# Decays made by ScalarE token by token, and all turns and fractions ahead of the coefficient sets, in a state-space and attention tower on 8 cores

**Profiler page.** One profiled execution on the slowest core, in us unless ns is written; L12 is line 12 of the kernel. 1 busy time (PEld: TensorE's weight loads), 2 busy tenths in 40 slices (PEclk: granted clock), 3 DMA queues, 4 the chain that ended last, 5 costly groups with the idle time before them and its releaser, 6 DMA issues.

```text
span 209.4 us, 3448 instructions; the slowest of 8 cores (205.4 to 209.4 us)
## 1 busy us (share of the span) xinstructions
PE 156.0 (74%) x1312; PEld 128.9 (62%) x1312; DVE 146.9 (70%) x275; ACT 91.5 (44%) x155; POOL 121.7 (58%) x115
## 2 busy tenths in 40 slices
PE   0091077005947889889999984999999799999983
PEld 0091076005946878889999983976553557688730
DVE  5599999930466862696645699676559898936762
ACT  5678933397364423765602420422551623111440
POOL 4693999409999995199982791044249526601100
PEclk9997559655699999999999996699999999999985
DMA  4883000000000000015674898540480000000014
GB/s 79 224 271 132 3 0 3 0 2 0 3 0 0 3 3 0 3 42 199 221 225 123 203 232 168 122 185 0 96 205 0 3 0 0 3 0 0 2 41 161
DMA packets 8736, 15.49 MB, mean 74 GB/s; under 512 B 3024, under 2 KB 4304, under 8 KB 8720
## 3 DMA queue, kind: packets, MB, share of 16 engines
q1 hardware_dynamic: 8720, 15.27, 26.5%
HBM read 11.08 MB, written 1.05 MB: 58 GB/s over the span
## 4 chain that ended last, share of the span: by engine, by line
PE 50%; POOL 21%; DVE 10%; issue 8%; DMA 4%; ACT 4%; SPq 1%; DVEq 0%; POOLq 0%; ACTq 0%
POOL e_re L464 4%; POOL dec L451 4%; PE bank L1123 4%; POOL e_im L466 4%; POOL e_re L463 4%; DMA wkv<-w_kv 4%; PE bank L1270 4%; PE bank L1272 4%; PE bank L1271 4%; PE bank L1115 3%; PE bank L1147 3%; PE bank L1148 3%; PE bank L1149 3%; POOL e_im L468 3%; PE bank L1190 2%
## 5 line engine op out<-in xcount | busy, mean ns | idle before, releaser
L1093 PE MATMUL bank<-g_re,e_re 64*128 64x128 f32 (+1 forms) x256 | 29.1, 305 | 31.9 <-ACT x_t L585 14.4
L370 POOL TENSOR_TENSOR w_lo<-raw,w_hi 128x1024 fp32r<-128x1024 f32 x16 | 38.4, 2426 | 19.5 <-ACT w_hi L621 19.5
L1093 PEld LDWEIGHTS bank<-g_re,e_re 64*128 64x128 f32 x256 | 22.8, 213 | 33.3 <-issue 25.9
L1093 PE MATMUL bank<-g_im,e_im 64*128 64x128 f32 (+1 forms) x256 | 27.9, 296 | 0.0
L1093 PEld LDWEIGHTS bank<-g_im,e_im 64*128 64x128 f32 x256 | 22.7, 213 | 0.0
L835 DVE BATCH_NORM_STATS2 bst<-bank 128x6 f32<-128x512 f32 x20 | 12.8, 687 | 9.4 <-PE bank L1115 8.6
L1147 PE MATMUL bank<-xt_hi,w_hi 128*128 128x256 f32 x64 | 18.9, 296 | 0.0
L621 ACT ACTIVATE w_hi<-raw 128x1024 fp32r<-128x1024 f32 x16 | 16.5, 1053 | 5.4 <-DMA raw<-w_q 5.4
L813 DVE TENSOR_TENSOR g_re<-bank,k_re 128x480 f32<-128x480 f32 (+1 forms) x11 | 7.0, 638 | 16.7 <-PE bank L1093 16.7
L513 POOL TENSOR_SCALAR_AFFINE_SELECT p_t<-p_t 128x1024 f32<-128x1024 f32 x8 | 8.7, 1092 | 16.8 <-ACT p_t L673 16.8
L1148 PE MATMUL bank<-xt_lo,w_hi 128*128 128x256 f32 x64 | 18.3, 286 | 0.0
(11 more groups left out here) (183 smaller groups left out, 413.8 us busy)
## 6 DMA issues: line engine op xcount, KB each, us to landing
raw<-w_q SPq DMA_DIRECT2D x8, 512.0 KB, 5.2
raw<-w_out SPq DMA_DIRECT2D x8, 512.0 KB, 4.7
q_stack<-q_hi SPq DMA_DIRECT2D x16, 128.0 KB, 2.9
q_stack<-q_lo SPq DMA_DIRECT2D x8, 128.0 KB, 2.4
out<-h SPq DMA_DIRECT2D x4, 256.0 KB, 2.1
c_all<-c_in SPq DMA_DIRECT2D x1, 640.0 KB, 7.5
wkv<-w_kv SPq DMA_DIRECT2D x1, 512.0 KB, 8.6
bo_all<-bo SPq DMA_DIRECT2D x1, 512.0 KB, 5.4
```

Source lines behind the costliest of these rows:

```text
L370: ops.tensor_tensor(w_lo[:, n % KD, :], raw[n % SLOTS][:, :], w_hi[:, n % KD, :].bitcast(F32), ALU.subtract)\
L1093: ins = mm(bank[u * 2 + h][:, cols], e1[c % E1_BUFS][rows, i, :], gt[u][rows, cols], start=first, stop=not first, skip_group_check=True)
```

**Old kernel.**

- median of 3 runs: 210.47 us (210.42 to 211.91)
- the profiled execution: 211.7 us, span 209.4 us on its slowest core
- busy share PE, DVE, ACT, POOL: 74%, 70%, 44%, 58%
- exponent products on POOL (L451): 11, together 15.6 us
- first coefficient product starts (DVE L807): 24.64 us
- channel sum on DVE (L770, c_sum): 12.88 us, takes 1.05 us
- first chunk's sums start (PE L1093): 27.69 us
- third chunk's sums start (PE L1093): 49.56 us
- granted clock, slices from 36.6 to 57.6 us: 0.6, 0.5, 0.5, 0.6

**Reference program.**

```python
dt = jnp.exp(log_dt)
A = -jnp.exp(inv_A_real) + 1j * A_imag
dtA = A * dt[:, None]
Cc = Bc[None, :, :] * Cc
Cc = Cc * (jnp.exp(dtA) - 1.0) / A
ell = jnp.arange(L, dtype=jnp.float32)
V = jnp.exp(dtA[:, :, None] * ell)
K = 2.0 * jnp.einsum('chn,hnl->chl', Cc, V).real
...
h = h + _L0_attn_ref(_layernorm(h, axis=-1), ...)
h = h + _L0_ffn_ref(_layernorm(h, axis=-1), ...)
```

**Change tried.** ScalarE makes the decay of one token pair with one activation, exp(scale * step), with the pair's rate as the per-partition scale; the exponent products on GpSimd are gone. GpSimd makes all eight turn parts and the channel sum first, then only powers. VectorE takes five fractions before the coefficient tables and the other three before the first coefficient set. ScalarE makes the decays of five chunks before the phases and the others after them, and its negations run further ahead of its copies.

```diff
 E1_BUFS = 3
 FRAC_BUFS = 4
-DEC_BATCHES = [(0, 3), (3, 5), (5, 7), (7, 9), (9, NCH)]
+DEC_EARLY = 5
...
-            def exponents(c):
-                j0, k = CHUNKS[c]
-                js = slice(j0, j0 + k)
-                g.tensor_tensor(dec[:, js, :], bcast(sm["ar"][:, js], 2, L1),
-                                bcast(steps[:, NPH:NPH + L1], 1, k), ALU.mult).then_inc(exponents_ready, 1)
-
             def powers(c):
                 (j0, k), u = CHUNKS[c], c % E1_BUFS
                 js = slice(j0, j0 + k)
                 pool.wait_ge(trig_ready, 3 * (part_of(c) + 2))
-                pool.wait_ge(decay_ready, batch_of(c) + 2)
+                pool.wait_ge(decay_ready, c + 2)
                 if c >= E1_BUFS:
                     pool.wait_ge(positions_summed, 2 * (c - E1_BUFS + 1))
...
-            turn_part(0)
-            turn_part(1)
-            for c in range(0, 3):
-                exponents(c)
-            for n in range(2, 5):
+            for n in range(PHASE_PARTS):
                 turn_part(n)
-            powers(0)
-            turn_part(5)
-            exponents(3)
-            exponents(4)
-            powers(1)
-            turn_part(6)
-            turn_part(7)
-            exponents(5)
-            exponents(6)
-            powers(2)
-            exponents(7)
-            exponents(8)
-            powers(3)
-            exponents(9)
-            exponents(10)
-            for c in range(4, NCH):
+            pool.wait_ge(b_c_loaded, 32)
+            g.tensor_tensor(c_sum[:, :, :], c_all[:, 0, :, :], c_all[:, 1, :, :], ALU.add).then_inc(channels_summed, 1)
+            for c in range(NCH):
                 powers(c)
             pool.wait_ge(positions_summed, 2 * NCH)
...
-            def decays(n):
-
-                c0, c1 = DEC_BATCHES[n]
-                js = slice(CHUNKS[c0][0], sum(CHUNKS[c1 - 1]))
-                act.wait_ge(exponents_ready, c1)
-                a.activation(dec[:, js, :], dec[:, js, :], ACT.Exp).then_inc(decay_ready, 1)
+            def decays(c):
+
+                j0, k = CHUNKS[c]
+                for j in range(j0, j0 + k):
+                    ins = a.activation(dec[:, j, :], steps[:, NPH:NPH + L1], ACT.Exp, scale=sm["ar"][:, j:j + 1])
+                ins.then_inc(decay_ready, 1)
...
+            for c in range(DEC_EARLY):
+                decays(c)
             phases(0, frac_first[:, :, :], slice(0, NJ), slice(0, PH_FIRST))
             a.activation(sm["sh"], frac_first[:, :, PH_RUN + 1], ACT.Sin, scale=-0.5 * TURN_IN).then_inc(half_sine_ready, 1)
             act.wait_ge(half_sine_ready, 1)
             a.activation(sm["q2"], sm["sh"], ACT.Square, scale=ROOT2).then_inc(half_sine_ready, 1)
             phase_part(0)
+            negate_sines(0)
             phase_part(1)
+            negate_sines(1)
             act.wait_ge(colsum_summed, 1)
             act.wait_ge(router_summed, 1)
             a.activation(colsum[:, :], bank[0][:, 0:NB * 2 * HD], ACT.Copy).then_inc(colsum_kept, 1)
             a.activation(rw_sum[:, :], bank[0][:, P:P + NE], ACT.Copy).then_inc(router_sum_kept, 1)
-            decays(0)
-            negate_sines(0)
-            negate_sines(1)
             for n in range(2, PHASE_PARTS):
                 phase_part(n)
-            decays(1)
-            negate_sines(2)
-            decays(2)
+                if n in (3, 5, 7):
+                    negate_sines(n // 2 + 1)
+            decays(5)
+            decays(6)
+            negate_sines(5)
+            decays(7)
+            decays(8)
+            negate_sines(6)
             positions(0)
-            negate_sines(3)
-            decays(3)
+            decays(9)
+            negate_sines(7)
             positions(1)
-            negate_sines(4)
-            decays(4)
+            decays(10)
             for c in range(2, NCH):
+                if c + 6 < NCH:
+                    negate_sines(c + 6)
                 positions(c)
-                if c + 3 < NCH:
...
-            fraction(1)
-            ch.mark(tt(c_sum[:, :, :], c_all[:, 0, :, :], c_all[:, 1, :, :], ALU.add))
+            for n in range(1, 5):
+                fraction(n)
             dve.wait_ge(half_sine_ready, 2)
             k2 = ch.mark(ts(priv["m"], s["q2"], -1.0, 1.0, ALU.mult, ALU.add))
...
             ch.mark(tt(e0_re[:, :, :], dec0, cos_t[:, :, 0:L0], ALU.mult))
             ch.link(tt(e0_im[:, :, :], dec0, sin_t[:, :, 0:L0], ALU.mult))
-            fraction(2)
             fr, fi = bcast(priv["fr"], 2, L0), bcast(priv["fi"], 2, L0)
...
-                dve.wait_ge(angle_ready, min(c + 5, PHASE_PARTS + 1))
+                dve.wait_ge(angle_ready, PHASE_PARTS + 1)
+                dve.wait_ge(channels_summed, 1)
                 ch.mark(tt(both(k), table(tab_re), channels(c_sum[:, js, :]), ALU.mult))
...
             ch.wait()
-            for n in range(3, PHASE_PARTS):
-                if n >= 4:
-                    coefficients(n - 4)
+            for n in range(5, PHASE_PARTS):
                 fraction(n)
-            for c in range(PHASE_PARTS - 4, NCH):
+            for c in range(NCH):
                 coefficients(c)
```

More of the change, by code:

```diff
@@ L247, in build @@
         turns_ready = sem("turns_ready")
-        exponents_ready = sem("exponents_ready")
+        channels_summed = sem("channels_summed")
         decay_ready = sem("decay_ready")
@@ L354, in part_of @@
             return (j0 + k - 1) // PJ
-        def batch_of(c):
-            return [n for n, (c0, c1) in enumerate(DEC_BATCHES) if c0 <= c < c1][0]
         def room_free(eng, n):
@@ L598, in _ @@
             a.activation(rw_sum[:, :], bank[0][:, P:P + NE], ACT.Copy).then_inc(router_sum_kept, 1)
-            decays(0)
-            negate_sines(0)
-            negate_sines(1)
             for n in range(2, PHASE_PARTS):
                 phase_part(n)
-            decays(1)
-            negate_sines(2)
-            decays(2)
+                if n in (3, 5, 7):
[6 more added lines that the diff above has]
+            negate_sines(6)
             positions(0)
-            negate_sines(3)
-            decays(3)
+            decays(9)
+            negate_sines(7)
             positions(1)
-            negate_sines(4)
-            decays(4)
+            decays(10)
             for c in range(2, NCH):
+                if c + 6 < NCH:
+                    negate_sines(c + 6)
                 positions(c)
-                if c + 3 < NCH:
-                    negate_sines(c + 3)
             def weight_high(n):
```

**Forecast.** Bound: a ring of GpSimd's powers, TensorE's sums, ScalarE's copies and negated sines. Chunk 2 near 45.8 us, 10.1 us a turn to 91, plus 10: 101 against 83.7, about 16 us slower; 226 us, range 216 to 230.

**Outcome.** Run time went up by 17.6%.

| | before | changed |
|---|---|---|
| median time | 210.47 us (210.42 to 211.91) | 248.16 us (247.70 to 248.34) |
| ratio, with its 95% interval | 1 | 1.176 (1.171 to 1.181) |
| span of the profiled execution's slowest core | 209.4 us | 246.4 us |
| first chunk's sums start | 27.69 us | 35.63 us |
| third chunk's (chunk 2, counted from 0) sums start | 49.56 us | 50.52 us |

The change makes the kernel 17.6% slower.

A forecast was written before the change was run, and what follows sets the result against it.

The forecast's parts named there:

- the ring: Chunks 2 to 6: ScalarE's new order makes powers, negation, copy and sums wait on one another, so nothing overlaps; 10.1 us a turn.
- the length of a turn: Chunks 2 to 6: powers 3.7, negation 0.45, copy 0.95, hand-overs 0.2, sums 4.8 at TensorE's low clock; 10.1 us.
- the rest is unchanged: Work behind the last chunk's sums: claimed to take as long as before the change.
- the start: First chunk: starts about 4.8 us later, near 32.4 us, as the first coefficient set waits for all eight fractions.
- The first closed turn: Chunk 2: claimed to start near 45.8 us, after the first two chunks' sums end near 39.7 us.
- the last four chunks: Chunks after chunk 6, which ends near 91 us: claimed to add 10 us, so the sums end at 101 us.
- the sum's own rounding: End of the sums, 101 us against 83.7 before: taken as about 16 us slower, allowing a little for the clock rising earlier.
- the other side: Negations early enough that chunks go at 3.7 us each from 45.8 us; ends near 206 us; chance of faster 0.04.

**Why the prediction was wrong in its size.**

The prediction said slower, 226 us with a range of 216 to 230, because ScalarE's new order closes a ring of waits. The kernel took 248.2 us, 210.5 before. The direction and the ring were right, the sum was too small by 22 us.

**The main cause is the ring.** ScalarE runs in order, and (chunks counted from 0) the change put the copy of chunk c behind the negated sines for chunk c+6. Those need a buffer that the powers of chunk c+4 release; these powers need the buffer that the sums of chunk c+1 release; and the sums of chunk c+2 need the copy. So in chunks 2 to 6 sums, powers, negation and copy follow one another, 10.2 to 10.8 us a turn, where from chunk 4 on they had followed every 3.6 us. Put alone into the old kernel this order takes it from 210.5 to 246.5 us; with the copies put ahead of the negations again the changed kernel takes 199.4 us, and with four buffers for the negated sines in place of two, every instruction in the changed order, 201.4 us.

**Right: the length of a turn.** The prediction took 10.1 us, with the sums at TensorE's low clock after a pause of 5.3 us. The pauses were 5.5 us, and the sums took 4.6 to 5.3 us. In the ring each group of four matmuls starts 0.43 us behind the one before for most of a chunk, at the granted clock's lower level, 1.2 GHz (the granted clock is 0.52 from 50.6 to 55.6 us); at 2.4 GHz it is 0.22 us. Ahead of every such chunk TensorE had paused for 5.5 to 6.4 us. With TensorE kept busy in four of the pauses by matmuls that add zeros, a chunk took 2.74 us, a turn 8.5 us, and the kernel 229.2 us. That agrees with the Trainium skill, "TensorE: Matmul & The Clock Gate", section "HAM oscillation — how this bites in real kernels", where a loop of short bursts and waits starts each burst at the low clock again.

**Wrong: "the rest is unchanged".** This is the step that failed most: the prediction put the work behind the sums at no change. From the end of the sums to the end of the kernel it took 138.0 us, 125.7 before: 12.3 us more with the same work in the same order, because the granted clock was 0.81 where it had been 1.00 in the first 40 us of it, between the two levels. In one execution of the changed kernel four cores kept a mean clock of 0.84 to 0.90; they took 231 to 233 us, the other four, at 0.76, 244 to 246. Without this loss the time would have been about 236 us, still above the range. The ring put alone into the old kernel brings the same 138.0 us, and all four of its executions had the lower clock on four to eight cores; the profiled executions with the ring opened have 125.6 and 125.9 us, and with filled pauses 125.7, all with 1.00 there. The Trainium skill, "TensorE: Matmul & The Clock Gate", section "Seeing it yourself", says that a limiter takes a whole die to 13/16 (0.8125) of the clock once three of its cores run dense matmuls. The level agrees with the 0.81 here. The trigger doesn't: in the kernel before all eight cores run matmuls 95% of the time from 84 to 125 us at 1.00, and where it is limited it is often two cores of a die and not four. The measurement decides. That this clock came in all eight executions with the ring and its empty pauses, on four to eight cores, is shown. It also came without them, on two cores with the copies put ahead (three of five executions) and on two or four in the kernel before (none, two and six of seven at three times), so that the pauses bring it about is likely but not shown; the mechanism is open.

**Wrong: the start.** The prediction had the first chunk start 4.8 us later, from four more fractions on VectorE. It started 7.9 us later, at 35.6 us, because the sum left out ScalarE's thirty decays ahead of the phases. One of them took 0.387 us, one every 0.295 us, 8.9 us for thirty; the first cosines came late, and the fifth fraction, which needs a buffer that they release, waited 3.5 us. By the Trainium skill, "ScalarE: Activation LUTs", section "What ACT_TABLE_LOAD costs", an estimate for 128 elements with one pointer operand is 186 + 0.833 x 128 + 93 = 386 ns, and 93 ns less from start to start; the trace agrees, with 386 ns in the median. The first closed turn began at 50.5 us and not at 45.8 as predicted: 3.2 us from the late first chunk, and 1.2 us because the first two chunks took 8.5 us and not 7.3.

So the missing 22 us are: 12.3 us of clock behind the sums; 4.7 us from the late first turn; 1.4 us from turns slightly longer than 10.1; 1.3 us in the last four chunks (11.3 us, not 10), which from 100.6 us on already ran at the lower clock (groups of four matmuls 0.27 us apart); the other 2 us are the sum's own rounding (16 us for 17.3) and the difference between times and spans.

**Right in kind, and not tested by the changed kernel: the other side.** The prediction's case for a faster kernel was that the chunks keep GpSimd's pace, near 206 us. With the ring opened they did, and the time was 199.4 to 201.4 us. By the traces there are two reasons. With the fractions ahead of the coefficient sets ScalarE is done with the phases at about 35 us instead of 43.9, the copy of the first chunk comes earlier, and chunk 2 starts at 45.7 us or earlier instead of 49.6 us. From there the sums need 27.7 us instead of 34.1, as 5.4 us of exponent products no longer stand among the powers on GpSimd. The rest of the change gains 9 to 11 us; its order on one engine costs 47 to 49.

**What to carry to other kernels.**

Before moving an operation ahead on an in-order engine, follow its wait back through every buffer that it needs, to the instruction now behind it: if the path comes back to the same engine, with few buffers, the operations run one after another, however little each engine is busy. Two more small buffers (3 KB per partition here) opened the ring without touching the order: 201.4 us for 248.2. And where a change adds pauses to TensorE, price the clock as well as the wait, in the pauses and behind them.

**What the runs showed of the hardware that was not expected.**

More work made the kernel faster: 176 matmuls that add zeros (352 records in the trace), put into four pauses of TensorE, took it from 248.2 to 229.2 us, 7 us in the ring and 12 us behind it. And the granted clock has a level near 0.81 under steady work, which cost 12.3 us in 138 and hit every execution of the kernels whose sums alternated between pauses and half clock just before, and only some of the others. It came on whole pairs of cores (0 and 1, 2 and 3, 4 and 5, 6 and 7): where it slowed one pair of a die, the other pair took some 10 to 17 us less.
